# A vision tower's feed-forwards: turning the normalised pair in fp32 and pairing half-height products

**Trace summary.** The page is one execution under the profiler, slowest core; times in us unless marked ns, Lnnn a source line. Parts: engine busy times, 40 slices in busy tenths (PEclk is TensorE's granted clock), DMA queues, the critical chain, the costliest instruction groups (busy, mean ns, idle before and its releaser), DMA issues. The chain is left out here.

```text
span 1090.7 us, 21455 instructions
## 1 busy us (share of the span) xinstructions
PE 1003.3 (92%) x7940; PEld 844.7 (77%) x7940; DVE 847.3 (78%) x2313; ACT 596.9 (55%) x1794; POOL 358.8 (33%) x280
## 2 busy tenths in 40 slices
PE   1499999999999999999995899997899999879998
PEld 1368778777777777787774789997788888779998
DVE  7688888888888888887788876683677777478884
ACT  1456556556556466465452556553555666455654
POOL 2364464565555554444324212211111111011110
PEclk9699999999999999999997899998899999989999
DMA  7965546446446454000001800000100000000000
GB/s 174 221 121 113 97 78 117 90 85 116 83 92 116 74 101 87 1 1 1 1 1 10 239 2 1 2 5 18 52 2 3 2 3 2 2 8 23 29 31 29
DMA packets 25298, 60.92 MB, mean 56 GB/s; under 512 B 3446, under 2 KB 16363, under 8 KB 24812
## 3 DMA queue, kind: packets, MB, share of 16 engines
q0 software_dynamic: 7056, 38.54, 18.5%
q1 hardware_dynamic: 18140, 21.02, 7.9%
HBM read 56.11 MB, written 3.15 MB: 54 GB/s over the span
## 5 line engine op out<-in xcount | busy, mean ns | idle before, releaser
L637 PE MATMUL ring<-w,xs 128*128 128x512 f32 (+1 forms) x640 | 165.9, 381 | 1.0 <-DVE xs L359 0.6
L516 ACT ACTIVATE probs<-s_ps,nmax 128x128 f32<-128x128 f32 x384 | 140.9, 430 | 7.9 <-DVE nmax L371 7.9
L637 PEld LDWEIGHTS ring<-w,xs 128*128 128x128 f32 x640 | 113.0, 191 | 29.2 <-DVE xs L359 7.2
L643 PE MATMUL o_ps<-g,probs_t 128*128 128x192 f32 x768 | 132.8, 330 | 0.9 <-ACT probs_t L510 0.9
L510 ACT ACTIVATE probs_t<-ring 128x512 f32<-128x512 f32 x96 | 50.6, 598 | 147.2 <-PE ring L626 147.2
L643 PEld LDWEIGHTS o_ps<-g,probs_t 128*128 128x128 f32 x768 | 126.8, 193 | 1.3 <-issue 1.3
L1193 PE MATMUL hid_ps_f<-xs_f,w 128*128 128x256 f32 x768 | 121.5, 290 | 6.2 <-DVE xs_f L948 6.2
L1112 ACT ACTIVATE gf_f<-hid_ps_f,b 128x256 f32<-128x256 f32 x192 | 79.7, 466 | 82.3 <-PE hid_ps_f L1195 81.9
L1193 PEld LDWEIGHTS hid_ps_f<-xs_f,w 128*128 128x128 f32 x768 | 108.0, 195 | 6.8 <-issue 3.8
L254 POOL TENSOR_TENSOR rstd<-mv,nhalf 128x1 f32<-128x1 f32 x32 | 55.4, 1732 | 172.6 <-DVE mv L324 172.6
L268 POOL TENSOR_TENSOR probs<-probs,rinv 128x1536 f32<-128x1536 f32 x32 | 88.1, 2753 | 52.2 <-DVE rinv L379 52.2
(11 more groups left out here) (190 smaller groups left out, 2156.2 us busy)
## 6 DMA issues: line engine op xcount, KB each, us to landing
wte_acc<-in_wte POOLq DMA_DIRECT2D x49, 768.0 KB, 9.7
cls_a<-in_a SPq DMA_DIRECT2D x10, 576.0 KB, 10.1
out<-h SPq DMA_DIRECT2D x16, 192.0 KB, 2.0
x_pad<-in_x SPq DMA_DIRECT2D x2, 1152.0 KB, 31.1
raw<-in_ffn_w SPq DMA_DIRECT2D x4, 384.0 KB, 7.3
g<-in_w_o SPq DMA_DIRECT2D x1, 1152.0 KB, 9.9
g<-in_w_o SPq DMA_DIRECT2D x2, 576.0 KB, 14.4
probs<-in_w_o SPq DMA_DIRECT2D x1, 1152.0 KB, 21.7
```

Of the source, the lines that this page charges most:

```text
L516: ins = nc.scalar.activation(probs[:, q, i, :], s_ps[:, j, L * (i % HG):L * (i % HG) + L], ACT.Exp, bias=nmax[:, q, i:i + 1], scale=-1.0, ...
L637: nc.tensor.matmul(ring[b][:, 0:hi - lo], stack[i], w5[:, i, lo:hi], start=(i == 0), stop=False)
L643: ins = nc.tensor.matmul(o_ps[:, 0:D], probs_t[:, j, :], g[q][:, D * j:D * j + D], start=(j == 0), stop=(j == H - 1))
```

**Timings so far.**

| what | value |
|---|---|
| time, median of 3 | 1089.76 us (1089.47 to 1090.37) |
| profiled execution: own time, span | 1092.5 us, 1090.7 us |
| busy over the span: TensorE, VectorE, ScalarE, GpSimd | 1003.3, 847.3, 596.9, 358.8 us |
| TensorE's wait before its first hidden product, first feed-forward (at 602.82 us) | 3.60 us |
| the same, second feed-forward (at 961.72 us) | 0.80 us |

**Computes.**

```python
x = layernorm(h)                       # 192 channels, no gain
y = gelu(x @ W1 + b1) @ W2             # 192 -> 768 -> 192, exact gelu
h = h + y                              # the first adds b2 too; its six class tokens go through experts
```

**Modification.** Before, the normalised pair was split into high and low parts ahead of the transposes; now it is transposed as fp32 and split as it is taken out of the bank. Its last 64 channels are written twice, so that the second transposed tile holds channels 128 to 191 in its upper and again in its lower 64 rows. `w1` shrinks to three tiles: the high part of channels 0 to 127, their low part, and a tile with the last 64 channels twice, high in one half of the rows and low in the other (which is which depends on the hidden block). So each hidden block takes four products of 128 rows and one of 64 rows, and the 64-row products of blocks c and c + 3 stand one after the other, on different row halves and different banks.

```diff
-STACKS = ([(0, 128, 0)], [(128, 192, 0), (0, 64, 64)], [(64, 192, 0)])
+STACKS = ([(0, 128, 0)], [(128, 192, 0), (128, 192, 64)])
+W1_HI, W1_ENDS, W1_LO = 0, 1, 2
+ENDS_LOW = ((slice(64, 128), slice(0, 384)), (slice(0, 64), slice(384, HID)))
...
-        x_ps = [psum(f"x_ps{i}", [128, BANK]) for i in range(PAIR)]
-        hid_ps = [psum(f"hid_ps{i}", [128, BANK]) for i in range(3)]
+        x_ps = psum("x_ps", [128, BANK])
+        hid_ps = [psum(f"hid_ps{i}", [128, BANK]) for i in range(4)]
+        HID_AT = ((0, 0), (0, T2), (2, 0), (1, 0), (1, T2), (3, 0))
+        UNIT = ((0, 1), (3, 4), (2, 5))
+        UNIT_SLICE = (slice(0, 2), slice(3, 5), slice(2, 6, 3))
...
-            def low_part(u, q):
-                dve.wait_ge(xn_hi, u + 1)
-                nc.vector.tensor_tensor(xn[q][:, :, D:2 * D], xf[:], f32(xn[q][:, :, 0:D]),
-                                        ALU.subtract).then_inc(xn_lo, 1)
-                dve.wait_ge(xn_lo, u + 1)
-
-            def take_xs(u, q):
-                for i in range(PAIR):
-                    dve.wait_ge(x_in_bank, u * PAIR + (i + 1))
-                    nc.vector.tensor_copy(xs[q][:, :, L * i:L * i + L],
-                                          x_ps[i][:, 0:3 * L].rearrange("p (s l) -> p s l", l=L)).then_inc(xs_ready, 1)
+            def split_x(u, q):
+                dve.wait_ge(x_in_bank, u + 1)
+                hi, lo = (x[q][:].rearrange("p c t -> p (c t)") for x in (xs_hi, xs_lo))
+                nc.vector.tensor_copy(hi, x_ps[:]).then_inc(xs_hi_ready, 1)
+                dve.wait_ge(xs_hi_ready, u + 1)
+                nc.vector.tensor_tensor(lo, x_ps[:], f32(hi), ALU.subtract).then_inc(xs_lo_ready, 1)
...
-            def high_part(u, q):
+            def double_ends(u, q):
+
                 act.wait_ge(xf_ready, u * PAIR + PAIR)
-                nc.scalar.activation(xn[q][:, :, 0:D], xf[:], ACT.Copy).then_inc(xn_hi, 1)
+                nc.scalar.activation(xf[q][:, :, D:2 * L], xf[q][:, :, L:D], ACT.Copy).then_inc(ends_ready, 1)
...
             def transpose_x(u, q):
-                pe.wait_ge(xn_lo, u + 1)
-                if not (isinstance(u, int) and u == 0):
-                    pe.wait_ge(xs_ready, u * PAIR)
+                pe.wait_ge(ends_ready, u + 1)
+                if u > 0:
+                    pe.wait_ge(xs_lo_ready, u)
                 for i in range(PAIR):
-                    for s in range(3):
-                        ins = nc.tensor.transpose(x_ps[i][:, L * s:L * s + L].bitcast(F32R),
-                                                  xn[q][:, i, L * s:L * s + L], identr[:])
-                    ins.then_inc(x_in_bank, 1)
+                    for c in range(2):
+                        at = T2 * c + L * i
+                        ins = nc.tensor.transpose(x_ps[:, at:at + L], xf[q][:, i, L * c:L * c + L], ident[:])
+                ins.then_inc(x_in_bank, 1)
+
+            def block_of(c):
+                bank, at = HID_AT[c]
+                return hid_ps[bank][:, at:at + T2], slice(128 * c, 128 * c + 128)
+
+            def open_block(q, c):
+                dst, cols = block_of(c)
+                rows = slice(0, 64) if c < 3 else slice(64, 128)
+                nc.tensor.matmul(dst, w1[rows, W1_ENDS, cols], xs_lo[q][rows, 1, :], start=True, stop=False,
+                                 skip_group_check=True)
+
+            def fill_block(q, c):
+                dst, cols = block_of(c)
+                nc.tensor.matmul(dst, w1[:, W1_HI, cols], xs_hi[q][:, 0, :], start=False, stop=False, skip_group_check=True)
+                nc.tensor.matmul(dst, w1[:, W1_HI, cols], xs_lo[q][:, 0, :], start=False, stop=False, skip_group_check=True)
+                nc.tensor.matmul(dst, w1[:, W1_LO, cols], xs_hi[q][:, 0, :], start=False, stop=False, skip_group_check=True)
+                ins = nc.tensor.matmul(dst, w1[:, W1_ENDS, cols], xs_hi[q][:, 1, :], start=False, stop=True,
+                                       skip_group_check=True)
+                return ins
 
             def hidden(u, q):
-                pe.wait_ge(xs_ready, u * PAIR + PAIR)
-                for c in range(HJ):
-                    bank, at = hid_ps[c // 2], T2 * (c % 2)
-                    if c % 2 == 0 and not (isinstance(u, int) and u == 0):
-                        pe.wait_ge(gelu_ready, u * 3 + (c // 2 - 2))
-                    cols = slice(128 * c, 128 * c + 128)
-                    for s in range(4):
-                        nc.tensor.matmul(bank[:, at:at + T2], w1[:, s, cols], xs[q][:, s % 3, :], start=(s == 0),
-                                         stop=False)
-                    ins = nc.tensor.matmul(bank[:, at:at + T2], w1[:, 4, cols], xs[q][:, 1, :], start=False,
-                                           stop=True)
-                    if c % 2 == 1:
-                        ins.then_inc(hid_in_bank, 1)
+                pe.wait_ge(xs_lo_ready, u + 1)
+                if u > 0:
+                    pe.wait_ge(gelu_ready, u * 3 - 1)
+                for c in (0, 1):
+                    open_block(q, c)
+                    open_block(q, c + 3)
+                    ins = fill_block(q, c)
+                ins.then_inc(hid_in_bank, 1)
+                for c in (3, 4):
+                    ins = fill_block(q, c)
+                ins.then_inc(hid_in_bank, 1)
+                if u > 0:
+                    pe.wait_ge(gelu_ready, u * 3)
+                for c in (2, 5):
+                    open_block(q, c)
+                for c in (2, 5):
+                    ins = fill_block(q, c)
+                ins.then_inc(hid_in_bank, 1)
```

More of the change, by code:

```diff
@@ L46, in load_feed_forward @@
     return n + 2
-FF_LOADS = 6
+FF_LOADS = 5
+ENDS_LOW = ((slice(64, 128), slice(0, 384)), (slice(0, 64), slice(384, HID)))
 SCALE = float(D) ** -0.5
@@ L761, in feed_forward_phase @@
         raw1, raw2, b1, w1, w2 = keep["raw1"], keep["raw2"], keep["b1"], keep["w1"], keep["w2"]
-        xf = sb("xf", [L, PAIR, D])
-        xn = [sb(f"xn{q}", [L, PAIR, 2 * D], F32R) for q in range(2)]
-        xs = [sb(f"xs{q}", [128, 3, T2], F32R) for q in range(2)]
+        xf = [sb(f"xf{q}", [L, PAIR, 2 * L]) for q in range(2)]
+        xs_hi = [sb(f"xs_hi{q}", [128, 2, T2], F32R) for q in range(2)]
+        xs_lo = [sb(f"xs_lo{q}", [128, 2, T2], F32R) for q in range(2)]
         gf = sb("gf", [128, HJ, T2])
@@ L802, in feed_forward_phase @@
         xf_ready = sem("xf_ready")
-        xn_hi = sem("xn_hi")
-        xn_lo = sem("xn_lo")
+        ends_ready = sem("ends_ready")
         x_in_bank = sem("x_in_bank")
-        xs_ready = sem("xs_ready")
+        xs_hi_ready = sem("xs_hi_ready")
+        xs_lo_ready = sem("xs_lo_ready")
         hid_in_bank = sem("hid_in_bank")
@@ L819, in feed_forward_phase @@
             w_lo = sem("w_lo")
-            w_pad = sem("w_pad")
             b2_added = sem("b2_added")
@@ L935, in centre @@
                 for i in range(PAIR):
-                    nc.vector.tensor_scalar(xf[:, i, :], h[:, u * PAIR + i, :], mv[:, q, i, 0:1], rstd[:, q, i:i + 1],
+                    nc.vector.tensor_scalar(xf[q][:, i, 0:D], h[:, u * PAIR + i, :], mv[:, q, i, 0:1], rstd[:, q, i:i + 1],
                                             ALU.subtract, ALU.mult).then_inc(xf_ready, 1)
-            def low_part(u, q):
-                dve.wait_ge(xn_hi, u + 1)
-                nc.vector.tensor_tensor(xn[q][:, :, D:2 * D], xf[:], f32(xn[q][:, :, 0:D]),
-                                        ALU.subtract).then_inc(xn_lo, 1)
-                dve.wait_ge(xn_lo, u + 1)
-            def take_xs(u, q):
-                for i in range(PAIR):
-                    dve.wait_ge(x_in_bank, u * PAIR + (i + 1))
-                    nc.vector.tensor_copy(xs[q][:, :, L * i:L * i + L],
-                                          x_ps[i][:, 0:3 * L].rearrange("p (s l) -> p s l", l=L)).then_inc(xs_ready, 1)
+            def split_x(u, q):
[4 more added lines that the diff above has]
+                nc.vector.tensor_tensor(lo, x_ps[:], f32(hi), ALU.subtract).then_inc(xs_lo_ready, 1)
             def low_gelu(u, q, i):
-                c = slice(2 * i, 2 * i + 2)
+                c = UNIT_SLICE[i]
                 dve.wait_ge(g_hi, u * 3 + (i + 1))
@@ L1039, in step @@
                 if ahead2:
-                    take_xs(u + 2, q)
+                    split_x(u + 2, q)
                 if ahead3:
@@ L1046, in step @@
                     normalise(u + 4, q)
-                if ahead3:
-                    low_part(u + 3, 1 - q)
                 if ahead1:
@@ L1056, in _ @@
             normalise(2, 0)
-            low_part(0, 0)
             if first:
[L1059 to L1064, removed]
+                dve.wait_ge(w_hi, 1)
+                nc.vector.tensor_tensor(w1[:, W1_LO, :], raw1[:, 0, :], f32(w1[:, W1_HI, :]), ALU.subtract).then_inc(w_lo, 1)
+                for rows, cols in ENDS_LOW:
+                    nc.vector.tensor_tensor(w1[rows, W1_ENDS, cols], raw1[rows, 1, cols], f32(w1[rows, W1_ENDS, cols]),
```

(47 more changed lines are left out.)

**Effect.** Run time went up by 1.9%.

| | before | after |
|---|---|---|
| median | 1089.62 us (1089.30 to 1090.37) | 1111.01 us (1107.98 to 1112.11) |
| span of the profiled execution | 1090.7 us | 1108.6 us |
| one pair of images in the second feed-forward | 7.54 us | 8.22 us |
| start of the first hidden product, first feed-forward | 602.82 us | 599.25 us |

The ratio is 1.019, 95% interval 1.0172 to 1.0208: 21.4 us lost. The period of a pair is the distance between the starts of its transposes: 1059.71 to 1067.25 before, 1042.61 to 1050.83 after. It grew by 0.68 us, and 32 pairs at that are 21.8 us. In the middle of the first feed-forward the products of the class tokens' experts stand in between and the period is longer, but it grew by about as much: 10.16 us before (648.73 to 658.89) and 10.90 after (648.42 to 659.32).

A forecast was written before the change was run, and what follows sets the result against it. TensorE was taken to bound both feed-forwards. Products (0.25 us) and transposes (0.03) save 0.28 x 32 = 9 us, the starts 1.5: 1089.8 - 9 - 1.5 = 1079 us, range 1073 to 1087.

The forecast's parts named there:

- TensorE sets the pace: Both feed-forwards: only TensorE's own time counts, busy 15.00 of 15 and 30.00 of 30 us; about 7.5 us per image pair.
- neither became the limit: Off the path: VectorE handles 1,024 columns per pair for 1,152, ScalarE copies 128 for 384, so neither limits.
- The halves run side by side: Hidden layer: 64-row products on upper and lower array halves overlap, as the attention's 24 32-row products do within 0.90 us.
- A pair of halves at 0.12 us plus 0.04 for changing height, saving 0.25 us per pair of images: Hidden layer: three pairs of 64-row products replace six narrow fifths, 3 x (0.244 - 0.16) = 0.25 us saved.
- Four fp32 transposes at 0.11 us for six at 0.08: Transposes ahead of the hidden layer: 0.44 us where six took 0.47, saving 0.03 per pair of images.
- About 1.5 us back at the two starts, of which the second pair's split gives a little away: Feed-forward starts: of waits of 3.60 and 0.80 us about 1.5 returns; second pair's two-operation split gives a little away.
- The strongest way to the other side: Hidden layer: halves do not overlap, each change drains the array; 14 us lost, less 2.5, near 1101 us; slower 0.07.

**Why the prediction was wrong.**

**The main cause.** The kernel lost 21 us because TensorE pays about 0.38 us each time its stream of products goes from whole height (128 rows) to half height (64 rows) and back, and the change does that three times per pair of images. Three kernels give the price:

- In the changed kernel a pair of images spends 0.53 us on the transposes and 4.29 on the hidden layer, 4.82 in all; with the same products issued over all 128 rows 0.35 + 3.68 = 4.03. That is 0.79 / 3 = 0.26 us per pair of halves, on top of the 0.12 that running two halves side by side saves: 0.38.
- With the six halves in one run, and so one change per pair of images, the time from one pair of images to the next is 7.45 us against 7.43 with whole products: the change costs what three side-by-side pairs of halves save (3 x 0.12 = 0.36), and 0.02 more, 0.38. That kernel took 1094.4 us.
- In the kernel before with its fifth product cut to 64 rows, six lone halves per pair of images, each block of five products took 0.98 us in place of 0.60: 0.38. That kernel took 1172.2 us, 83 more than before.

With the opening products put back to whole height and all else as changed, the kernel took 1085.0 us, 26 us less than the changed one and 0.4% less than the kernel before (ratio 0.9956, 0.9935 to 0.9978). So the halves are the loss, and the rest of the change, with the added low x low term in the spare rows, is a small gain.

**TensorE sets the pace: right.** It was taken that only its own time counts in both feed-forwards. After the change it is still busy 30.00 of 30 us in the second one, with VectorE at 22.33 and ScalarE at 16.10, so neither became the limit, as was said.

**The halves run side by side: right.** Two of them, 0.38 us each, end within 0.38 us together.

**A pair of halves at 0.12 us plus 0.04 for changing height, saving 0.25 us per pair of images: this step failed.** The size and with it the sign of the sum were wrong: two halves between whole products occupy 0.50 us, so the change of height is 0.38 and not 0.04. The hidden layer lost 0.63 us per pair of images (4.29 for 3.66), and the first change took 0.18 more from the transposes ahead of it (0.53 us, where they take 0.35 with whole products behind them). The 0.04 was called an estimate and was worked out from no row. The row on split products that stood beside it, the attention's 24 products of 32 rows within 0.90 us, is an average over a run of equal products; it holds the price of the change once per run and so could not show it. The trace of the kernel before had a hint at the seam, where products of another shape follow:

```profile
904.16 0.95 PE L1550 MATMUL bank_a<-kt_a,qt_a 32*128 32x128 f32 x24
904.93 0.90 PE L1565 MATMUL bank_a<-qm_a,kt_a 32*128 32x128 f32 x24
905.84 0.86 PE L1576 MATMUL bank_a<-probs_t_a,xp_a 128*32 128x128 f32 x24
```

The first 24 products of 32 rows take 0.77 us up to 24 of the same height (904.16 to 904.93), and these take 0.91 up to products of 128 rows (904.93 to 905.84). The 0.14 us more may be the price of that seam; no run tested it. The weight loads of the changed kernel tell it too: at a seam a load starts together with its product, in the middle of a run 0.12 us ahead of it. The Trainium skill, "TensorEngine Tiling (Array Packing)", section Key Properties, says "Mode switching requires drain", and names another tile of the same mode as free of it. By that rule the trace agrees: halves that alternate between upper and lower rows follow one another without a gap (six with the change back in 0.55 us), and only the seams with whole products cost.

**Four fp32 transposes at 0.11 us for six at 0.08: right in direction, too small.** With whole products behind them the four took 0.35 us where 0.44 was expected and six took 0.47 before; in the changed kernel the change of height behind them ate that (0.53).

**About 1.5 us back at the two starts, of which the second pair's split gives a little away: right in direction, both sizes too small.** In the first feed-forward the way from the first operation on the statistics to the first hidden product shrank from 9.45 to 7.83 us, 1.6 less. (The product starts 3.6 us earlier, at 599.25 for 602.82, but 2.0 of that lie ahead of the feed-forward, where the code of the kernel before alone gave starts 4.5 us apart, 588.84 and 593.37.) In the second it came 0.7 us earlier, counted from the attention's last product (968.66 - 961.6 for 961.72 - 954.0). Its wait for VectorE grew there from 0.80 to 1.51 us, since high and low part are now made one behind the other, but the transposes start sooner by more than that. So 2.3 us came back. With the halves left whole, the second pair's first hidden product came 8.45 us behind the first pair's in the first feed-forward, 7.06 before, and 7.29 in the second, 6.93 before: 1.8 of the 2.3 us were given away, and the longer wait for VectorE in front of it, 1.51 us for 0.86 and 0.93, is 1.2 of that. The rest was not split.

**The strongest way to the other side** was put at 1101 us, if the halves did not overlap and each change drained the array at 0.15 us per pair of halves. Its first half did not come true, as the halves overlap. Its second, a price for each change, did, at more than twice that price (0.38 us), and the kernel ended at 1111, beyond that too.

**Summed up from the rows:** 32 x 0.68 = 21.8 us were lost in the time per pair of images, 2.3 came back at the two starts, and 2.0 lie ahead of the first feed-forward: 17.5 of the 17.9 us between the two profiled spans. With the halves left whole, the time per pair of images gained 0.11 us (7.54 to 7.43), 3.5 us in all, and the starts gave 2.3 and took 1.8, about 4 us together; that kernel gained 4.6 us in its median. Its profiled span is 6.2 us shorter (1090.7 to 1084.5), but 1.7 of that lie ahead of the first feed-forward and 0.8 in the attention, which the change leaves as it is.

**What to carry to other kernels.**

Ahead of splitting the array, count the seams, the places where half-height and whole products meet, and not the products: two half-height products side by side save one slot (0.12 us at 256 columns of fp32r), and going there and back costs about three such slots (0.38 us). By these numbers halves pay only when more than three pairs stand in one run (three pairs broke even here, 7.45 for 7.43 us; more were not tried). With fewer it was cheaper to fill the spare rows with zeros or with a harmless term and keep the height. Where halves are gathered into a run, look at what the run then has to wait for: here the wait at each of the two starts grew from 1.51 to 3.25 us.

**What the runs showed of the hardware.**

- A change from 128-row to 64-row products and back cost 0.38 us in three different kernels, at the full clock, with one, two or six halves in between. In the profile it doesn't appear as idle time: PE stays at 30.00 of 30 us, because the recorded durations cover it. It shows in the distance between starts (0.20, 0.32 and 0.22 us for 0.12) and in gaps of the weight loads (26.73 of 30 us for 30.00).
- Not every height below 128 rows costs this. In the kernel before, the class tokens' products of 96 rows start 0.12 us behind a whole product, as another whole one would (652.75 and 652.87 us), and their weights are loaded ahead, from 652.75 us.
- The seam is paid behind a transpose as well: four fp32 transposes of 128 x 128 took 0.35 us up to a whole product, and 0.53 us up to a half product.
- A half-height product saves nothing by itself: with one of five products cut to 64 rows and no partner, a block took 0.98 us, with five whole ones 0.60.
